# A graph network and attention kernel: the attention product of 31 of 32 pairs computed as three passes over split operands

### What is the reference?

```python
def hypergraph_conv(x, adj, W, b):
    H = (adj != 0);  w = adj[:, 0, :]
    Dn = 1 / (H @ w);  Be = 1 / H.sum(axis=1)
    return Dn * (H @ (Be * (H^T @ (x @ W.T)))) + b

h  = layer_norm(relu(hypergraph_conv(x, adj, W1, b1)), gamma, beta)   # 256 -> 512
x1 = _layernorm(x + hypergraph_conv(h, adj, W2, b2) + x)               # 512 -> 256
weight = adj * exp((x1 Wq^T + bq) (x1 Wk^T + bk)^T)
weight = weight / weight.sum(axis=2)
out = _layernorm(x1 + weight @ (x1 Wv^T + bv))
```

### What does the change do?

The attention product of pairs 0 to 30 reads high and low parts: ScalarE makes `val_hi` (in place of the copy `val`) and `pT_hi`, VectorE makes `val_lo` and `pT_lo`. The last pair keeps the float32 product. With it the order of the stages on all engines is changed: values and scores of a pair move from the end of one TensorE iteration to the start of the next, a node matrix and one half of `sx` move between them and attention, and the programs of ScalarE, VectorE and GpSimd, head and tail included, are ordered anew.

```diff
 attention on TensorE
-                    wait(pe, pT_ready, p.number + 1)
+                    wait(pe, pT_lo_ready, p.number + 1)
...
-                        last = pe.matmul(b_att[g][:, 0:D + 2], pT[:, g, :], val[:, g, :], start=True, stop=True)
+                        last = three_passes(b_att[g][:, 0:D + 2], pT_hi[:, g, :], pT_lo[:, g, :], val_hi[:, g, :], val_lo[:, g, :],
+                                            True, True)
 iteration on TensorE
             def iteration(p):
+                values(p.back(4))
+                scores(p.back(4))
                 sh(p.back(2), 1)
+                node_matrix(p)
+                x1_transposed(p.back(3))
                 sh(p.back(2), 0)
-                x1_transposed(p.back(3))
+                sx(p, 0)
                 attention(p.back(4))
                 out2(p.back(2), 1)
                 out1(p.back(1), 1)
                 out1(p.back(1), 0)
                 out2(p.back(2), 0)
-                node_matrix(p)
+                sx(p, 1)
                 z_transposed(p.back(3))
-                sx(p, 0)
-                sx(p, 1)
-                values(p.back(3))
-                scores(p.back(3))
 ScalarE
-                        last = act.activation(val[:, g, 0:D], b_val[g][:, 0:D], ACT.Copy)
-                    last.then_inc(val_copied, 1)
+                        last = act.activation(val_hi[:, g, 0:D], b_val[g][:, 0:D], ACT.Copy)
+                    last.then_inc(val_hi_ready, 1)
+            def split_pT(p):
...
+                    act.activation(pT_hi[:, :, :], pT[:, :, :], ACT.Copy).then_inc(pT_hi_ready, 1)
             def iteration(p):
                 normalise_h(p.back(2), 1)
+                copy_values(p.back(4))
+                exponential(p.back(4))
                 normalise_h(p.back(2), 0)
-                exponential(p.back(4))
-                copy_values(p.back(4))
                 split_sh(p.back(2), 1)
+                split_pT(p.back(4))
+                copy_s(p)
+                split_x1T(p.back(3))
...
 VectorE
+            def split_values(p):
...
+                    for g in range(G):
+                        last = dve.tensor_tensor(val_lo[:, g, 0:D], b_val[g][:, 0:D], val_hi[:, g, 0:D].bitcast(F32),
+                                                 ALU.subtract)
+            def split_pT(p):
...
+                    dve.tensor_tensor(pT_lo[:, :, :], pT[:, :, :], pT_hi[:, :, :].bitcast(F32),
+                                      ALU.subtract).then_inc(pT_lo_ready, 1)
 GpSimd, weigh
-                    wait(pool, att_done, p.back(1).number + 1)
+                    wait(pool, pT_lo_ready, p.back(1).number + 1)
```

More of the change, by code:

```diff
@@ L176, in build @@
         val = sb("val", [P, G, D + 2])
+        val_hi = sb("val_hi", [P, G, D + 2], F32R)
+        val_lo = sb("val_lo", [P, G, D + 2], F32R)
         r_bias = sb("r_bias", [P, G])
@@ L179, in build @@
         pT = sb("pT", [P, G, C])
+        pT_hi = sb("pT_hi", [P, G, C], F32R)
+        pT_lo = sb("pT_lo", [P, G, C], F32R)
         den_rec = sb("den_rec", [P, G])
@@ L571, in _ @@
             pe.wait_ge(wvT_lo_ready, 4)
+            node_matrix(pair(3))
+            out1(pair(2), 1)
+            out1(pair(2), 0)
+            sx(pair(3), 0)
+            out2(pair(1), 0)
+            sx(pair(3), 1)
             z_transposed(pair(0))
-            values(pair(0))
-            scores(pair(0))
             over_pairs(pe, iteration, start=4, end=PAIRS)
             k = PAIRS - 1
+            values(pair(PAIRS - 4))
+            scores(pair(PAIRS - 4))
+            sh(pair(k - 1), 1)
             out1(pair(k), 1, att_behind=ATT_BEHIND + 1)
@@ L580, in _ @@
             x1_transposed(pair(k - 2))
-            sh(pair(k - 1), 1)
+            out2(pair(k - 1), 1)
             sh(pair(k - 1), 0)
             attention(pair(k - 3), first_ahead=FIRST_AHEAD + 1)
-            out2(pair(k - 1), 1)
+            values(pair(k - 2))
             out2(pair(k - 1), 0)
+            z_transposed(pair(k - 2))
+            sh(pair(k), 1)
             sh(pair(k), 0)
-            sh(pair(k), 1)
-            z_transposed(pair(k - 2))
-            out2(pair(k), 0)
+            scores(pair(k - 2))
             out2(pair(k), 1)
             x1_transposed(pair(k - 1))
-            values(pair(k - 2))
-            scores(pair(k - 2))
+            out2(pair(k), 0)
+            values(pair(k - 1))
             z_transposed(pair(k - 1))
+            attention(pair(k - 2))
             x1_transposed(pair(k))
-            attention(pair(k - 2))
-            values(pair(k - 1))
             scores(pair(k - 1))
+            last_values(pair(PAIRS - 1), 0)
             z_transposed(pair(k))
-            last_values(pair(PAIRS - 1), 0)
             attention(pair(k - 1))
@@ L704, in copy_values @@
                     for g in range(G):
-                        last = act.activation(val[:, g, 0:D], b_val[g][:, 0:D], ACT.Copy)
-                    last.then_inc(val_copied, 1)
+                        last = act.activation(val_hi[:, g, 0:D], b_val[g][:, 0:D], ACT.Copy)
+                    last.then_inc(val_hi_ready, 1)
+            def split_pT(p):
+                if p.exists():
+                    wait(act, att_done, p.back(1).number + 1)
+                    wait(act, pT_ready, p.number + 1)
+                    act.activation(pT_hi[:, :, :], pT[:, :, :], ACT.Copy).then_inc(pT_hi_ready, 1)
             def exponential(p):
@@ L743, in iteration @@
                 normalise_h(p.back(2), 1)
+                copy_values(p.back(4))
+                exponential(p.back(4))
                 normalise_h(p.back(2), 0)
-                exponential(p.back(4))
-                copy_values(p.back(4))
                 split_sh(p.back(2), 1)
-                normalise_y(p.back(5))
[L749 to L754, removed]
+                split_pT(p.back(4))
+                copy_s(p)
+                split_x1T(p.back(3))
+                split_sh(p.back(2), 0)
+                copy_x1T(p.back(3))
+                relu(p.back(1), 1)
+                relu(p.back(1), 0)
+                normalise_y(p.back(5))
+                split_sx(p)
                 copy_zT(p.back(3))
-                split_sx(p)
             copy_s(pair(0))
@@ L774, in _ @@
             split_sh(pair(0), 0)
+            split_wvT()
             split_sx(pair(2))
-            split_wvT()
             normalise_h(pair(1), 1)
@@ L779, in _ @@
             split_sh(pair(1), 1)
+            copy_s(pair(3))
+            split_x1T(pair(0))
             split_sh(pair(1), 0)
-            copy_s(pair(3))
+            copy_x1T(pair(0))
             relu(pair(2), 1)
-            split_x1T(pair(0))
             relu(pair(2), 0)
-            copy_x1T(pair(0))
             split_sx(pair(3))
@@ L790, in _ @@
             k = PAIRS - 1
+            normalise_h(pair(k - 1), 1)
+            copy_values(pair(k - 3))
+            exponential(pair(k - 3))
             normalise_h(pair(k - 1), 0)
-            exponential(pair(k - 3))
-            copy_values(pair(k - 3))
-            normalise_h(pair(k - 1), 1)
+            split_pT(pair(k - 3))
+            split_sh(pair(k - 1), 1)
+            split_x1T(pair(k - 2))
             relu(pair(k), 1)
             relu(pair(k), 0)
-            split_sh(pair(k - 1), 1)
-            split_x1T(pair(k - 2))
             split_sh(pair(k - 1), 0)
             copy_x1T(pair(k - 2))
+            normalise_h(pair(k), 1)
             normalise_h(pair(k), 0)
-            normalise_h(pair(k), 1)
+            copy_zT(pair(k - 2))
+            split_sh(pair(k), 1)
+            copy_values(pair(k - 2))
             split_sh(pair(k), 0)
-            split_sh(pair(k), 1)
-            copy_zT(pair(k - 2))
+            exponential(pair(k - 2))
             normalise_y(pair(k - 4))
             split_x1T(pair(k - 1))
+            split_pT(pair(k - 2))
             copy_x1T(pair(k - 1))
-            exponential(pair(k - 2))
-            copy_values(pair(k - 2))
+            copy_zT(pair(k - 1))
+            copy_values(pair(k - 1))
             split_x1T(pair(k))
-            copy_zT(pair(k - 1))
+            exponential(pair(k - 1))
             copy_x1T(pair(k))
-            copy_values(pair(k - 1))
-            exponential(pair(k - 1))
             normalise_y(pair(k - 3))
+            split_pT(pair(k - 1))
             copy_zT(pair(k))
@@ L994, in score_bias @@
                     last.then_inc(r_ready, 1)
+            def split_values(p):
+                if p.exists():
+                    wait(dve, att_done, p.back(1).number + 1)
+                    wait(dve, val_hi_ready, p.number + 1)
+                    for g in range(G):
+                        last = dve.tensor_tensor(val_lo[:, g, 0:D], b_val[g][:, 0:D], val_hi[:, g, 0:D].bitcast(F32),
+                                                 ALU.subtract)
+                    last.then_inc(val_copied, 1)
+            def split_pT(p):
+                if p.exists():
```

(157 more changed lines are left out.)

14 lines of the change are left out of this document (3 added, 11 removed).

### Where does the old version spend its time?

How to read it: one execution, slowest core, us unless ns; L and a number is a source line. 1 busy time by engine, 2 the same in 40 slices (tenths; PEclk the granted TensorE clock), 3 DMA queues, 4 the chain that set the end, 5 groups by cost and what they waited for, 6 DMA issues and landing times.

```text
span 466.3 us, 11843 instructions
## 1 busy us (share of the span) xinstructions
PE 455.8 (98%) x3398; PEld 432.4 (93%) x3398; DVE 370.7 (80%) x1235; ACT 282.4 (61%) x582; POOL 306.9 (66%) x525
## 2 busy tenths in 40 slices
PE   8998999999999999999999999999999999999993
PEld 7898999999999999999999999999999999999992
DVE  4878888777888777888877888877788887788865
ACT  3635556577555667655657755566765565774663
POOL 3555677766667867666776766686766677677743
PEclk9989999999999999999999999999999999999998
DMA  7411021211222110121221022221011221101012
GB/s 247 139 45 48 1 70 67 70 30 42 68 69 70 67 57 28 50 67 67 67 67 39 28 67 67 67 67 61 25 50 67 67 69 57 49 12 36 0 35 92
DMA packets 20255, 27.92 MB, mean 60 GB/s; under 512 B 2560, under 2 KB 11264, under 8 KB 20224
## 3 DMA queue, kind: packets, MB, share of 16 engines
q1 hardware_dynamic: 19872, 27.53, 18.0%
q10 hardware_dynamic: 288, 0.00, 0.0%
q0 software_dynamic: 64, 0.00, 0.0%
HBM read 19.14 MB, written 8.39 MB: 59 GB/s over the span
## 4 chain that ended last, share of the span: by engine, by line
PE 94%; DVE 3%; DMA 1%; issue 0%; ACT 0%; SPq 0%; POOLq 0%; DVEq 0%; POOL 0%; ACTq 0%
PE bank L332 19%; PE bank L334 19%; PE bank L333 19%; PE bank L410 12%; PE bank L470 6%; PE bank L481 6%; PE bank L386 6%; PE bank L434 3%; PE bank L377 3%; DMA w1T<-in_L_gnn_W_dram 1%; DVE x L976 1%; PE bank L353 0%; PE bank L345 0%; PE bank L363 0%; DVE h_pre L944 0%
## 5 line engine op out<-in xcount | busy, mean ns | idle before, releaser
L657 ACT ACTIVATE h_relu<-h_pre 128x512 f32<-128x512 f32 x64 | 40.4, 632 | 105.3 <-DVE h_pre L944 104.4
L332 PE MATMUL bank<-w2g_hi,sh_hi 128*128 128x256 f32 x256 | 77.8, 304 | 0.1
L1241 POOL TENSOR_TENSOR ln_rstd<-ln_ve,neg_half 128x2 f32<-128x2 f32 x95 | 67.5, 711 | 7.5
L333 PE MATMUL bank<-w2g_lo,sh_hi 128*128 128x256 f32 x256 | 72.3, 282 | 0.0
L334 PE MATMUL bank<-w2g_hi,sh_lo 128*128 128x256 f32 x256 | 72.3, 282 | 0.0
L959 DVE TENSOR_TENSOR sh_lo<-bank,sh_hi 128x512 fp32r<-128x512 f32 x64 | 44.0, 689 | 30.0 <-ACT sh_hi L671 29.9
L410 PE MATMUL bank<-s_mat,h_norm 128*128 128x128 f32 x512 | 62.6, 275 | 0.0
L1239 POOL TENSOR_TENSOR ln_ve<-ln_mv,eps_row 128x2 f32<-128x2 f32 x63 | 12.8, 203 | 72.8 <-DVE ln_mv L928 72.6
L410 PEld LDWEIGHTS bank<-s_mat,h_norm 128*128 128x128 f32 x512 | 59.8, 192 | 0.1
L332 PE MATMUL bank<-w1T_hi,sx_hi 128*128 128x512 f32 x128 | 51.2, 400 | 0.5 <-DVE sx_lo L936 0.5
L332 PEld LDWEIGHTS bank<-w2g_hi,sh_hi 128*128 128x128 f32 x256 | 48.9, 191 | 2.5 <-issue 0.6
(11 more groups left out here) (118 smaller groups left out, 1302.8 us busy)
## 6 DMA issues: line engine op xcount, KB each, us to landing
x_in<-in_x_dram SPq DMA_DIRECT2D x32, 256.0 KB, 2.8
out_dram<-y SPq DMA_DIRECT2D x31, 256.0 KB, 2.1
adj_in<-in_adj_dram SPq DMA_DIRECT2D x32, 128.0 KB, 2.8
adjT<-in_adj_dram SPq DMA_DIRECT2D x32, 128.0 KB, 2.6
w1T<-in_L_gnn_W_dram SPq DMA_DIRECT2D x2, 256.0 KB, 4.0
w2T<-in_L_gnn_W_dram SPq DMA_DIRECT2D x1, 512.0 KB, 7.0
b_rows<-in_L_gnn_b_dram SPq DMA_DIRECT2D x1, 256.0 KB, 5.9
wq_nat<-in_L_gnn_Wq_w_dram SPq DMA_DIRECT2D x1, 256.0 KB, 5.3
```

The source lines that it names most:

```text
L332: pe.matmul(psum, hi, r_hi, start=start, stop=False)
L333: pe.matmul(psum, hi, r_lo, start=False, stop=False)
L657: act.activation(h_relu[:, g, :], h_pre[:, g, :], ACT.Relu).then_inc(relu_done[g], 1)
L1241: pool.tensor_tensor(rstd[:, :], ve[:, :], neg_half[:, :], ALU.pow).then_inc(rstd_done, 1)
```

### How fast was the old version?

| | before |
|---|---|
| time, median of 3 | 467.31 us |
| profiled execution: own time / span | 468.13 us / 466.3 us |
| TensorE matmul busy | 455.8 us (98%) |
| VectorE busy | 370.7 us (80%) |
| ScalarE busy | 282.4 us (61%) |
| GpSimd busy | 306.9 us (66%) |
| granted TensorE clock, mean | 0.992 |
| chain that ended last | PE 94%, DVE 3%, DMA 1% |
| line 481 (attention product) in that chain | 6% |
| TensorE busy in 440.00 to 466.30 us | 19.00 of 26.30 us |

### Did it help?

New time over old: 1.0273, so slower.

The changed kernel takes 480.16 us (median of 4 runs, 479.18 to 480.7) against 467.34 us for the kernel before in the same session: a ratio of 1.0273, 95% interval 1.0249 to 1.0297. It is 12.8 us slower; 4.4 us faster had been forecast.

A forecast was written before the change was run, and what follows sets the result against it. TensorE's streaming of the stages was taken to bound the kernel; 0.15 us saved in each of 31 pairs, 4.65 us in all, less a few tenths in the tail, gave 462.9 us, between 461.4 and 466.5.

The forecast's parts named there:

- the moves of the other stages: On TensorE: moving other stages takes no columns off it, and float32/fp32r switches show no visible cost; nothing counted.
- TensorE alone sets the time before: Steady state of the loop: TensorE busy 60.00 of 60.00 us, VectorE 48.09, ScalarE 39.47, GpSimd 41.87.
- The product becomes 0.15 us cheaper in each iteration, 4.65 us in all: Attention product on TensorE: 0.87 us becomes six passes of 0.72 us, saving 0.15 us in each of 31 pairs.
- The price of the passes: On TensorE: a pass of 258 columns costs 0.12 us, so two graphs of three passes cost 0.72 us.
- VectorE rises to nearly 90% and stays below TensorE: VectorE gains about 1.1 us per pair, rising from 80% to nearly 90% of an iteration of about 13.7 us.
- s_mat is ready 0.1 us before `sx` needs it, pT_lo 2.6 us after the scores; the path stays hidden: Path from scores to attention: stays hidden with little slack, as TensorE has about 3.1 us of other stages between.
- The way to the other side that was named: ScalarE in-order delivers s_mat 0.3 us late, stalling some 28 iterations; about 471 us; chance of slower 0.12.
- The instructions that were there before cost what they did: Implied for all engines: the prediction has no term for existing instructions getting longer.
- A few tenths in the tail, nothing in the head: Tail: the last pairs lack filler work, a few tenths of a us allowed; no term for the head.

### Why was the prediction wrong?

**The main cause.** The prediction gave the moves of the other stages no price, because they take no columns off TensorE. That is the step that failed. The new order moves the node matrix and half of `sx` from ahead of the scores to behind them. That shortens TensorE's time between the end of the first convolution and `sh`, the stage that multiplies by its normalised result h_norm. What must happen meanwhile (VectorE's first_conv and statistics, GpSimd's power, ScalarE's h_norm) takes 5.8 us in both kernels. TensorE and ScalarE in the kernel before:

```profile
230.62 0.28 PE L332 MATMUL bank<-w2g_hi,sh_hi 128*128 128x256 f32 x1
```
```profile
235.64 1.52 ACT L664 ACTIVATE h_norm<-h_relu,ln_shift,ln_rstd 128x512 f32<-128x512 f32 x2
```

Before, the second convolution began at 230.62 and `sh` at 237.10, 6.48 us later, and the first h_norm was done after some 5.8 us. The same points in the changed kernel:

```profile
250.44 0.28 PE L337 MATMUL bank<-w2g_hi,sh_hi 128*128 128x256 f32 x1
...
255.13 1.05 PE L475 MATMUL bank<-x1T,zT 128*128 128x128 f32 x8
```
```profile
255.40 0.82 ACT L670 ACTIVATE h_norm<-h_relu,ln_shift,ln_rstd 128x512 f32<-128x512 f32 x1 [0.61 <-DVE ln_shift L968]
```

From 250.44 to where `sh` would start with no wait, 0.89 us behind the scores at 255.13, are 5.6 us, while h_norm again needs 5.8 (it ends at 256.22). TensorE waits, and the iteration becomes a cycle through four engines of 14.12 us, against 13.6 us of TensorE's own stages. This is shown by runs: putting only the moments of h (the merging of h's statistics, from which h_norm is made) ahead of one bn_stats on VectorE, with the work unchanged, took the kernel from 480.2 to 472.9 us. And the new order with the old float32 product and no splits took 485.4 us, against 468 us for the kernel before, so the time is lost in the order and what it brings, and not in the three passes. Of those 17 us the order's two weak places make up nearly all: with the moments moved, and the clamp of the edge counts (below) written so that GpSimd doesn't hold it, the same kernel took 470.4 us.

**TensorE alone sets the time before.** This held: TensorE was busy for 60.00 of 60.00 us, and its weight loads ran ahead of their matmuls at `sh` and at attention; it was then carried over to the changed kernel, where it no longer did.

**The product becomes 0.15 us cheaper in each iteration, 4.65 us in all.** The price of the passes was right: they start 0.12 us apart, and half of `sx` with the product, waits taken off, costs TensorE 1.16 us against 1.32 with the float32 product in the same order. But with the moments moved and the clamp mended, the three passes took 473.2 us (1.0095 of the kernel before) and the float32 product 470.4 us (1.004). In the two traces 1.5 us of the difference lie in the loop. The high part of pT stands ahead of the copy of s_mat on ScalarE, and TensorE waits at `sx` for longer than the passes save, 0.24 us against 0.15.

**VectorE rises to nearly 90% and stays below TensorE.** It rose to 53.84 of 60 us, 90%, with the held clamp in it. What failed was to infer from the share that it is harmless: with the same work and two neighbours swapped the kernel was 7.3 us faster, so what counted was how late the moments stand in VectorE's program. How much the new subtractions delay them by themselves no run isolates.

**s_mat is ready 0.1 us before `sx` needs it, pT_lo 2.6 us after the scores; the path stays hidden.** Half of this failed. pT_lo was done some 3.3 us behind the end of the scores, 0.7 us later than forecast, but attention had no wait for it: it began 0.26 us after that. s_mat came too late. With the moments moved and the clamp mended it still ended 0.05 us before `sx` began, and `sx` had been held for it: that wait and the lost lead of its weight load were 0.24 us an iteration. The path to s_mat starts when ScalarE copies the values, 0.5 us behind their last matmul, as VectorE's r_bias stands in between; which of its terms the forecast had too short stays open. The way to the other side that was named, ScalarE delivering s_mat late, was one of two waits, with 0.18 of 0.51 us; the larger one, h_norm, was not looked at, as only the path from the scores to attention was costed and not the other paths that end behind the moved stages.

**The instructions that were there before cost what they did.** This was implied, and failed for one: the clamp of the edge counts, a tensor_scalar moved under GpSimd's residual addition, took 583 ns on average instead of 169, 13 us in all. Written as a tensor_reduce it took 157 ns and the kernel 474.4 us. With the clamp and the moments both mended the kernel took 473.2 us, with the moments alone 472.9: both shorten the same cycle, and the moments alone bring it down to where the wait for s_mat sets the iteration, 13.90 us.

**A few tenths in the tail, nothing in the head.** The tail took 0.2 us more, as allowed. The head took 1.2 us more in the profiled execution, which had no term. With the moments moved, where the program ahead of the loop is the same, the first y_pre came at 47.88 us, as in the kernel before (47.86), so this 1.2 us is not a fixed price of the new order; its cause is open.

Without its reordering the arithmetic does far worse: the splits in the old order took 513.5 us, with a wait of 1.4 us ahead of attention in each iteration. Other places for the splits in that order were not tried. The new order gave attention the window that it needs, and paid for it with the window to `sh`.

### What carries over to other kernels?

When stages move on the bottleneck engine, write down for every stage behind the move what it waits for, and compare the time that the engine still fills with the latency of that path: here 6.48 us had become 5.6 us, against 5.8 us of latency. In this loop a TensorE busy share of 99 to 100% didn't show waits of 0.1 to 0.2 us; starts from stage to stage, and a weight load that begins together with its matmul, do. Before taking back such a change, look for two neighbours to swap on the cycle: that alone was worth 7.3 us here, though no form of the change that was tried got below the kernel before (the nearest stayed 0.4% above it, with the float32 product).

### What did the runs show of the hardware?

- The clamp, a VectorE tensor_scalar from SBUF to SBUF on 128x2 elements, lasted until the GpSimd instruction that it met was over: 0.62 us when the residual addition had 0.6 us to go, 1.02 us when it began 0.05 us behind a GpSimd multiplication of 1.04 us, 0.17 us alone. As a tensor_reduce in the same place it took 0.156 to 0.159 us in all 32 cases. The Trainium skill, "SBUF — State Buffer", section "Who interferes with whom", says that a tensor_scalar can take the pair of ports that VectorE shares with GpSimd, that whoever comes second is then blocked until the other is done, and that tensor_reduce never contends on trn2. The traces agree with the last two, 1.02 us behind a GpSimd instruction and 0.157 us as a tensor_reduce; which ports are used no run here shows.
- A subtraction with both inputs in SBUF (pT_lo, 128x256) took 0.43 us, and 0.82 us where GpSimd was in a 1.27 us addition. The same section of the Trainium skill has a VectorE instruction with two SBUF inputs contend with a GpSimd instruction that reads SBUF; these two rows agree.
- A wait of TensorE at `sh` cost about 0.11 us more than its length, as the weight load then began together with its matmul and not 0.11 to 0.12 us ahead: eight float32 records of `sh` took 1.00 us from start to start behind a wait and 0.89 us without.
